# Strassen's seven products for eight in the up stage of an expert mixture

### Which function is being tuned?

```python
q = x + braak_embed[stages][..., None]
x = x + softmax(q @ key^T) @ key                     # per sequence
h = x
g = einsum('bsd,edf->ebsf', h, Wg)
u = einsum('bsd,edf->ebsf', h, Wu)
expert_outs = einsum('ebsf,efd->ebsd', silu(g) * u, Wd)
expert_output = einsum('be,ebsd->bsd', gating_probs, expert_outs)
shared = (silu(h @ Sg) * (h @ Su)) @ Sd
out = x + (1 - sg) * expert_output + sg * shared
```

### What was edited?

Two tiles of hidden features (p and p + 4) and two blocks of positions form a quad; with the two halves of D, the up products of a quad are one product of 2x2 by 2x2 squares, once for g and once for u. It is made by seven square products (Strassen's scheme in Winograd's form) of sums of the weights by sums of the inputs, in four banks. Sums of squares in the output are made by VectorE, with a ScalarE copy of the first product. An expert has eight quads; a slot of the program is the up products of the next quad, g and then u, and then the 24 down matmuls of the quad behind. The sums of the inputs are made once, those of the weights once per expert, in four chunks, which are loaded one at a time into one buffer; VectorE makes the sums and remainders of a chunk and ScalarE its high parts, in slots 0, 5, 6 and 7. The high part of the hidden values moves from VectorE to ScalarE and their remainder to GpSimd. For room, buffers share SBUF, all inputs of the attention are loaded ahead into buffers of their own, and the loops over its sequences are unrolled, with a few matmuls of the identity before the first transposes.

The diff is cut to the new code of the expert stage; the functions that it replaces are shown above. `t` counts quads, `gu` is 0 for g and 1 for u; `FP` is 4, `QUADS` 8.

```diff
+        def prep_of(e, i, last):
+            if i == 0:
+                return e * FP + 3, 3
+            if i >= 5 and not last:
+                return e * FP + FP + i - 5, i - 5
+            return None, None
...
+        def w_sums(eng, c):
+            eng.wait_ge(w_loaded, c * W_LOADS + W_LOADS)
+            def raw(i):
+                return w_raw[:, i, :, :]
+            eng.tensor_tensor(raw(4), raw(0), raw(3), ALU.add).then_inc(wsum_done, 1)
+            eng.tensor_tensor(raw(6), raw(1), raw(0), ALU.subtract).then_inc(wsum_done, 1)
+            eng.wait_ge(wsum_done, c * 4 + 1)
+            eng.tensor_tensor(raw(5), raw(4), raw(1), ALU.subtract).then_inc(wsum_done, 1)
+            eng.wait_ge(wsum_done, c * 4 + 3)
+            eng.tensor_tensor(raw(7), raw(2), raw(5), ALU.subtract).then_inc(wsum_done, 1)
+        def w_low(eng, c, p):
+            eng.wait_ge(w_hi_done, c * 2 + 1)
+            eng.tensor_tensor(uw_lo[p][:, 0:3], w_raw[:, 1:4], uw_hi[p][:, 0:3].bitcast(F32), ALU.subtract)
+            eng.tensor_tensor(dw_lo[:, p], d_raw[:, :, :], dw_hi[:, p].bitcast(F32), ALU.subtract)
+            eng.wait_ge(w_hi_done, c * 2 + 2)
+            eng.tensor_tensor(uw_lo[p][:, 3:7], w_raw[:, 4:8], uw_hi[p][:, 3:7].bitcast(F32), ALU.subtract).then_inc(w_ready, 1)
...
+            def product(ps, left, right, p, m, gu, begin):
+                passes = ((uw_hi, xb_lo), (uw_hi, xb_hi), (uw_lo, xb_hi))
+                for k, (w, a) in enumerate(passes):
+                    last = pe.matmul(ps[:, :], w[p][:, left, gu, :], a[m][:, right, :],
+                                     start=(begin and k == 0), stop=(k == 2), skip_group_check=True)
+                return last
+            def up(e, i, gu, after_y=0):
+                t = quad(e, i)
+                p, m = i % FP, i // FP % PAIRS
+                first = isinstance(t, int) and t == 0 and gu == 0
+                if gu == 0:
+                    if m == 0:
+                        pe.wait_ge(w_ready, e * FP + i // QUADS * FP + p + 1)
+                    if isinstance(e, int) and e == 0 and p == 0 and i < QUADS:
+                        pe.wait_ge(xblk_ready, m + 1)
+                if gu:
+                    pe.wait_ge(silu_done, t * 4 + 1)
+                elif not first:
+                    pe.wait_ge(h_done, t * 4 - 3)
+                product(pa, A11, B11, p, m, gu, True).then_inc(first_done, 1)
+                if not first:
+                    pe.wait_ge(c12_done, t * 2 + gu)
+                product(pb, S2, T2, p, m, gu, True).then_inc(up_done, 1)
+                if not first:
+                    pe.wait_ge(v_done, t * 2 + gu)
+                if after_y:
+                    pe.wait_ge(y_ready, after_y)
+                product(pc, S1, T1, p, m, gu, True).then_inc(up_done, 1)
+                if not first:
+                    pe.wait_ge(c21_done, t * 2 + gu)
+                product(pd, S3, T3, p, m, gu, True).then_inc(up_done, 1)
+                pe.wait_ge(first_copied, t * 2 + gu + 1)
+                product(pa, A12, B21, p, m, gu, False).then_inc(up_done, 1)
+                pe.wait_ge(q_done, t * 2 + gu + 1)
+                product(pb, S4, B22, p, m, gu, True).then_inc(up_done, 1)
+                pe.wait_ge(c22_done, t * 2 + gu + 1)
+                product(pd, A22, T4, p, m, gu, False).then_inc(up_done, 1)
...
+            def down(e, i):
+                t = quad(e, i)
+                p, opens, closes = i % FP, i % FP == 0, i % FP == FP - 1
+                for at, tile in enumerate((1, 2, 0, 3)):
+                    f, n = ((0, 0), (1, 1), (0, 1), (1, 0))[tile]
+                    if opens and at in (0, 2):
+                        if isinstance(t, int) and t == 0:
+                            pe.wait_ge(x1_ready, B)
+                        else:
+                            pe.wait_ge(down_taken, e * PAIRS * 2 + i // FP * 2 + (-1 if at == 0 else 0))
+                    pe.wait_ge(hi_done, t * 4 + at + 1)
                     for d in range(DT):
...
+            def slot(e, i, last):
+                if last and i == QUADS - 1:
+                    pe.wait_ge(h_done, quad(e, i) * 4 + 1)
+                    transpose_out(3, pa)
+                    down(e, i)
+                    return
+                up(e, i + 1, 0, i - FP if last and i > FP else 0)
+                up(e, i + 1, 1)
+                down(e, i)
+                if last and i >= FP:
+                    pe.wait_ge(v_done, 2 * quad(e, i + 1) + 2)
+                    transpose_out(i - FP, pc)
...
+            def copy_first(t, gu):
+                if not (isinstance(t, int) and t == 0 and gu == 0):
+                    act.wait_ge(c21_done, t * 2 + gu)
+                act.wait_ge(first_done, t * 2 + gu + 1)
+                act.copy(q_sum, pa[:, :]).then_inc(first_copied, 1)
+            def silu_11(t):
+                act.wait_ge(up_done, t * 12 + 4)
+                if not (isinstance(t, int) and t == 0):
+                    act.wait_ge(lo_done, t * 4 - 1)
+                act.activation(g_tile(0), pa[:, :], ACT.Silu).then_inc(silu_done, 1)
+            def silu_sum(tile, count, value):
+                act.wait_ge(count, value)
+                act.activation(g_tile(tile), g_tile(tile), ACT.Silu).then_inc(silu_done, 1)
+            def high(at, tile, t, order):
+                act.wait_ge(h_done, t * 4 + order)
+                if not (isinstance(t, int) and t == 0):
+                    act.wait_ge(down_read, t * 4 - 3 + at)
+                act.copy(h_hi[tile][:, :], g_tile(tile)).then_inc(hi_done, 1)
+            def gates(t):
+                copy_first(t, 0)
+                silu_11(t)
+                silu_sum(1, c22_done, t * 2 + 1)
+                silu_sum(2, c12_done, t * 2 + 1)
+                copy_first(t, 1)
+                silu_sum(3, c21_done, t * 2 + 1)
...
+            def slot(e, i, last):
...
+                if last and i == QUADS - 1:
+                    return
+                gates(t)
+                c, p = prep_of(e, i, last)
+                if p is not None:
+                    w_high(c, p)
+                if isinstance(e, int) and e == 0 and i == 1:
+                    x_high(1, (B11, B21, B22))
+                    x_sums_high(1)
+                high(0, 1, t, 2)
+                high(1, 2, t, 3)
+                if p is not None:
+                    w_sums_high(c, p)
+                high(2, 0, t, 1)
+                high(3, 3, t, 4)
...
+            def sum_q(t, gu):
+                dve.wait_ge(first_copied, t * 2 + gu + 1)
+                dve.wait_ge(up_done, t * 12 + 6 * gu + 1)
+                dve.tensor_tensor(q_sum, q_sum, pb[:, :], ALU.add).then_inc(q_done, 1)
+            def sum_v(t, gu):
+                dve.wait_ge(up_done, t * 12 + 6 * gu + 2)
+                dve.wait_ge(q_done, t * 2 + gu + 1)
+                dve.tensor_tensor(v_sum, q_sum, pc[:, :], ALU.add).then_inc(v_done, 1)
+            def sum_22(t, gu, dst):
+                dve.wait_ge(up_done, t * 12 + 6 * gu + 3)
+                dve.wait_ge(v_done, t * 2 + gu + 1)
+                dve.tensor_tensor(dst, v_sum, pd[:, :], ALU.add).then_inc(c22_done, 1)
+            def sum_12(t, gu, dst):
+                dve.wait_ge(up_done, t * 12 + 6 * gu + 5)
+                dve.tensor_tensor(dst, v_sum, pb[:, :], ALU.add).then_inc(c12_done, 1)
+            def sum_21(t, gu, dst):
+                dve.wait_ge(up_done, t * 12 + 6 * gu + 6)
+                dve.tensor_tensor(dst, q_sum, pd[:, :], ALU.add).then_inc(c21_done, 1)
+            def hidden(tile, t, order, u):
+                dve.wait_ge(silu_done, t * 4 + order)
+                dve.tensor_tensor(g_tile(tile), u, g_tile(tile), ALU.mult).then_inc(h_done, 1)
+            def g_part(t):
+                after = not (isinstance(t, int) and t == 0)
+                sum_q(t, 0)
+                sum_v(t, 0)
+                if after:
+                    dve.wait_ge(lo_done, t * 4 - 3)
+                sum_22(t, 0, g_tile(1))
+                if after:
+                    dve.wait_ge(lo_done, t * 4 - 2)
+                sum_12(t, 0, g_tile(2))
+                if after:
+                    dve.wait_ge(lo_done, t * 4)
+                sum_21(t, 0, g_tile(3))
+            def u_part(t):
+                sum_q(t, 1)
+                sum_v(t, 1)
+                if not (isinstance(t, int) and t == 0):
+                    dve.wait_ge(h_done, t * 4)
+                sum_22(t, 1, u_sum[0])
+                dve.wait_ge(up_done, t * 12 + 10)
+                hidden(0, t, 1, pa[:, :])
+                dve.wait_ge(c22_done, t * 2 + 2)
+                hidden(1, t, 2, u_sum[0])
+                sum_12(t, 1, u_sum[1])
+                dve.wait_ge(h_done, t * 4 + 2)
+                sum_21(t, 1, u_sum[0])
+                dve.wait_ge(c12_done, t * 2 + 2)
+                hidden(2, t, 3, u_sum[1])
+                dve.wait_ge(c21_done, t * 2 + 2)
+                hidden(3, t, 4, u_sum[0])
```

(278 more changed lines are left out.)

383 lines of the change are left out of this document (98 added, 285 removed).

### Where does the old version spend its time?

The page is one execution under the profiler, slowest core; times in us unless marked ns, Lnnn a source line. Parts: engine busy times, 40 slices in busy tenths (PEclk is TensorE's granted clock), DMA queues, the critical chain, the costliest instruction groups (busy, mean ns, idle before and its releaser), DMA issues.

```text
span 1235.0 us, 14613 instructions
## 1 busy us (share of the span) xinstructions
PE 1224.1 (99%) x5440; PEld 1014.1 (82%) x5440; DVE 673.2 (55%) x1217; ACT 270.7 (22%) x507; POOL 5.8 (0%) x17
## 2 busy tenths in 40 slices
PE   8999999999999999999999999999999999999998
PEld 6888888888888888888888888888888888888886
DVE  4754465456644564456544655465446645564443
ACT  4611131113211231113111311132112211231111
POOL 1000000000000000000000000000000000000000
PEclk9999999999999999999999999999999999999999
DMA  7320002000200020001100020002000200000000
GB/s 217 124 102 1 1 1 102 0 0 0 102 0 0 0 102 0 0 0 46 56 0 0 0 102 0 0 0 102 0 0 0 102 0 0 0 0 1 18 18 35
DMA packets 25298, 38.00 MB, mean 31 GB/s; under 512 B 1266, under 2 KB 20978, under 8 KB 25282
## 3 DMA queue, kind: packets, MB, share of 16 engines
q1 hardware_dynamic: 24928, 36.97, 8.5%
q0 software_dynamic: 352, 0.82, 0.3%
q10 hardware_dynamic: 2, 0.00, 0.0%
HBM read 35.69 MB, written 2.10 MB: 31 GB/s over the span
## 4 chain that ended last, share of the span: by engine, by line
PE 98%; DVE 1%; ACT 0%; DMA 0%; SPq 0%; issue 0%; DVEq 0%
PE bank L277 63%; PE bank L287 32%; PE bank L247 1%; PE bank L267 1%; DMA bias<-in_L_cond_braak_embed 0%; PE bank L322 0%; PE bank L255 0%; PE bank L231 0%; PE bank L237 0%; SPq L162 0%; DVE acc L481 0%; DVE h L493 0%; ACT L387 0%; DVE acc L508 0%; ACT x1hi L383 0%
## 5 line engine op out<-in xcount | busy, mean ns | idle before, releaser
L277 PE MATMUL bank<-x1lo,up_hi 128*128 128x512 f32 x1152 | 448.8, 390 | 0.9 <-DVE h L493 0.9
L277 PE MATMUL bank<-x1hi,up_lo 128*128 128x512 f32 x1152 | 448.2, 389 | 0.0
L277 PE MATMUL bank<-x1hi,up_hi 128*128 128x512 f32 x1152 | 448.2, 389 | 0.0
L493 DVE TENSOR_TENSOR h<-bank,silu 128x512 f32<-128x512 f32 x288 | 199.1, 691 | 338.9 <-PE bank L277 337.5
L387 ACT ACTIVATE silu<-bank 128x512 f32<-128x512 f32 x288 | 172.2, 598 | 786.9 <-PE bank L277 786.9
L277 PEld LDWEIGHTS bank<-x1lo,up_hi 128*128 128x128 f32 x1152 | 216.2, 188 | 46.3 <-issue 0.9
L277 PEld LDWEIGHTS bank<-x1hi,up_lo 128*128 128x128 f32 x1152 | 216.2, 188 | 45.0
L277 PEld LDWEIGHTS bank<-x1hi,up_hi 128*128 128x128 f32 x1152 | 216.2, 188 | 44.7
L287 PE MATMUL bank<-h_lo,down_hi 128*128 128x512 f32 x576 | 224.2, 389 | 0.0
L287 PE MATMUL bank<-h_hi,down_lo 128*128 128x512 f32 x576 | 224.1, 389 | 0.0
L287 PE MATMUL bank<-h_hi,down_hi 128*128 128x512 f32 x576 | 224.1, 389 | 0.0
(11 more groups left out here) (41 smaller groups left out, 152.3 us busy)
## 6 DMA issues: line engine op xcount, KB each, us to landing
up_in<-in_L_cond_Wg SPq DMA_DIRECT2D x7, 1024.0 KB, 4.8
up_in<-in_L_cond_Wu SPq DMA_DIRECT2D x7, 1024.0 KB, 6.8
down_in<-in_L_cond_Wd SPq DMA_DIRECT2D x7, 1024.0 KB, 9.0
xn<-in_x SPq DMA_DIRECT2D x8, 256.0 KB, 4.1
kn<-in_fside_BxSxS SPq DMA_DIRECT2D x8, 256.0 KB, 4.3
vn<-in_fside_BxSxS SPq DMA_DIRECT2D x8, 256.0 KB, 3.9
out<-y SPq DMA_DIRECT2D x8, 256.0 KB, 2.1
up_in<-in_L_cond_Wg SPq DMA_DIRECT2D x4, 256.0 KB, 3.1
```

Source lines behind the costliest of these rows:

```text
L277: last = pe.matmul(ps[j % 2][:, :], w[:, at + d, f * P:(f + 1) * P], a[:, d, n * BLK:(n + 1) * BLK], start=(d == 0 and k == 0), stop=(d == ...
L493: dve.tensor_tensor(h[j % 2][:, :], u_ps[j % 2][:, :], silu[j % 2][:, :], ALU.mult).then_inc(h_done, 1)
```

### What were the times without the change?

| | us |
|---|---|
| time, median of 3 (1236.2 to 1236.77) | 1236.66 |
| the profiled execution's own time | 1236.93 |
| its span in the trace | 1235.0 |
| TensorE matmul busy | 1224.1 (99%) |
| weight load busy | 1014.1 (82%) |
| VectorE busy | 673.2 (55%) |
| ScalarE busy | 270.7 (22%) |
| GpSimd busy | 5.8 |

### What was expected?

The prediction took TensorE to bound the kernel: 1237 us, less 98 for fewer matmuls, plus 60 for stalls behind VectorE, about 1200 us. The range was 1160 to 1245 us, with faster at 0.79.

### What happened to the run time?

New time over old: 1.0284, so slower.

The changed kernel takes 1272.16 us (1269.05 to 1272.71, four executions) against 1236.43 us in the same job: a ratio of 1.0284, 95% interval 1.0267 to 1.0300. It is slower by 36 us.

A forecast was written before the change was run, and what follows sets the result against it.

The forecast's parts named there:

- TensorE's saving: Expert stage: 66 matmuls per quad instead of 72, 432 fewer in 72 quads at 0.226 us, 98 us less.
- VectorE late after preparation and block end: Next quad's sums 4 to 5 us late there, other preparations 0.5 to 1 us; 6 to 8 us per expert, about 60.
- GpSimd keeps pace: Four subtractions of 512 columns per quad on GpSimd, each at most 2.7 us, so no time added.
- a rival at 0.2: GpSimd's subtractions delay VectorE by two 0.69 us passes in four quads of eight experts: 44 us more, 1244 us; chance 0.2.

### Why was the prediction wrong?

The forecast was about 1200 us, 1237 less 98 that TensorE saves plus 60 that VectorE's lateness costs, and faster; the kernel took 1272.2 us.

**The main cause.** GpSimd's remainders of the hidden values (a subtraction of two SBUF tensors) and VectorE's weight sums (two SBUF tensors as well) shut each other out. Two of the four sums of a chunk take 1.48 to 1.51 us where 0.42 us is their own time; VectorE comes 2.1 us late to the next quad's sums in 33 of 34 chunks. TensorE's last products of g wait for those sums, and for a copy that ScalarE makes only after it has read the weight sums: ScalarE waited 96.7 us for them in all. Behind a plain preparation the overlap costs TensorE 1.5 us (17.1 against 15.6 us), behind slot 7 2.2 us. With GpSimd filling the buffer with zeros, for as long but with hardly a read from SBUF, that wait was 23.8 us and the kernel took 1207.0 us where the change took 1272.2 us: 65 us, more than the 36 us by which the change is slower than the kernel before. That kernel leaves out the low part of the hidden values, so its time is the price of the overlap and not a gain that can be kept; no run kept the whole product and was faster than the kernel before.

**TensorE's saving: right, 10 us less than forecast.** The step was 432 matmuls less at 0.226 us, 98 us, a quad of 14.9 us. An undisturbed quad lasts 15.07 us with TensorE busy throughout, against 72 x 0.226 = 16.3 us before; over 72 quads that is about 88 us.

**VectorE late after preparation and block end: right in kind, too dear.** The prediction gave 0.5 to 1 us behind a preparation, 4 to 5 us behind slot 7, 6 to 8 us per expert. With the overlap gone a preparation costs 0.5 us (15.6 against 15.07 us) and slot 7, at full clock, 2.7 us (17.8 us): 3 x 0.5 + 2.7, and 0.2 behind the other block end, is 4.4 us per expert. Over the eight passages from one expert to the next that makes 35 us, where the sum had 60.

**GpSimd keeps pace, so it costs nothing in the likeliest case: the step that failed.** It does keep pace: a remainder takes 1.3 us when let alone (the median), four fill 5.2 us of a quad. But the step looked at GpSimd's time only and left what its reads do to VectorE to a rival at 0.2, priced at two VectorE passes of 0.69 us per preparation (44 us, 1244 us). The number of passes was right; the price was not: two passes of 0.42 us lost about 1.07 us each, most of one of GpSimd's passes of 1.3 us, and the overlap cost the kernel 65 us in all. The Trainium skill (SBUF — State Buffer, "Who interferes with whom") states this as a rule: a VectorE instruction with two SBUF inputs contends with a GpSimd instruction that reads SBUF, and not with one that only writes it. The runs agree on both halves: 1.5 us beside GpSimd's subtractions, 0.42 us beside its fills. Of its "Issue order, not op shape, decides who blocks" they bear out that the shape of VectorE's pass makes no difference (the order was not varied by itself): with the weight sums made by GpSimd instead, VectorE's remainders of 512 to 1024 columns each grew by 1.06 us, and the kernel still took 1265.1 us.

**The clock behind the longest stalls: not in the sum.** Before the change the granted clock was full but for the last microseconds. Now the longest stalls are followed by stretches at half of it (1.2 for 2.4 GHz). Windows of the changed kernel around one of them:

```profile
746.00:752.50 6.50, 2.41 (x9) 1.03 (x7) 6.29 (x14) 1.75 (x4) 3.30 (x2) 1.00 0.43 124
752.60:755.90 3.30, 3.30 (x8) 2.63 (x9) 1.16 (x2) 1.54 (x3) 0.00 (x0) 0.50 0.00 0
```

In the first window TensorE was busy for 2.4 of 6.5 us, and the timeline names VectorE's first sum as what it waited for longest:

```profile
750.94 0.50 PE L342 MATMUL bank<-xb_lo,uw_hi 128*128 128x512 f32 x1 [2.77 <-DVE sums L661]
```

Then it ran at 0.50, with a matmul every 0.43 us. With GpSimd filling, the quad behind slot 7 took 17.8 us in expert 2, at full clock, and 19.2 us in expert 5, at a mean of 0.91: 1.4 us for the clock. It came in some experts and not in others under equal work, and these runs don't show what decides it.

**The start: not in the sum.** The first up matmul comes at 55.6 us where it came at 45.8; in the trace of the change TensorE waits 8.2 us for the remainders of the input sums (L654) there, and its first nine up matmuls run at half clock. The 307th matmul of the expert stage starts at 120.7 us before the change, at 145.5 us after it and at 139.4 us with GpSimd filling. So the start costs 25 us, of which 6 leave with GpSimd's reads.

In sum, from 1236.4 us: 88 saved, 35 of VectorE's own lateness, 65 that leave with GpSimd's reads, about 8 of half clock that stay without them (six experts at 1.4 us) and 19 of the start make 1275 us, 3 over the 1272.2 measured. What in the start costs the 19 us, beyond the wait of 8.2, no run separated.

### What carries over to other kernels?

When work is moved from VectorE to GpSimd, look at which VectorE passes will run beside it: those with both operands in SBUF lost about 1.07 us each here, most of GpSimd's pass of 1.3 us, and those with one operand in PSUM kept their 0.69 us. Moving the passes that are hit to the other engine only hit the next ones (1265.1 us for 1272.2); what helped was that GpSimd didn't read then. And a saving on the engine that bounds the kernel is to be set against the longest stretch of the engine behind it, not against its average: VectorE was 76% busy and still ended last in four quads of eight.

### What did the runs show of the hardware that was not expected?

- GpSimd's subtraction of 128x512 took 1.26 us at the least and up to 2.08 us beside VectorE; its fill of 128x510 took 0.52 us and slowed no VectorE pass.
- At the edge of a loop VectorE stood still for 1.2 us when the passes ahead of it were short (eight of 2 columns, 0.13 us apart), and not at all when they had 256 columns; what it waits for there the trace does not name. Cutting the block end alone so brought 11 us (1261.5 us) where 40 us were expected, the clock having its part in it.
- The two losses behind slot 7 added up: in quads at full clock 2.2 us for the overlap and 2.1 us for the block end, down to 15.7 us with both away; with both there it was 21.5 us, of which 1.4 are half clock.
